# Packing the expert rows into 11 units with 32-column strips, routing logits inside the shared product, and a new order of the work, in a two-layer macaron network on one core

## The chip, the cores and the metric

The kernel runs on one NeuronCore of a Trainium2 chip. The metric is the time of one execution on the device in microseconds (us). The core has four computing engines that run their own instruction streams: TensorE (PE in the profile, with its weight loads as PEld), VectorE (DVE), ScalarE (ACT) and GpSimd (POOL). SyncE (SP) issues most of the DMAs. The engines are tied together by semaphores only.

## The reference

The input is `x` of shape (4, 512, 128) in float32. Six sublayers follow each other, each on a layer norm of the running `x`:

```python
x = x + 0.5 * ffn(ln(x))        # n = 0: y = ln(x) @ sign(W).T
x = x + ssm(ln(x))              # n = 1: complex diagonal recurrence over 512 steps, 64 states
x = x + 0.5 * ffn(ln(x))        # n = 2
x = x + 0.5 * moe(ln(x))        # n = 3
x = x + attention(ln(x))        # n = 4: linear attention, 16 heads, phi(v) = elu(v) + 1
x = x + 0.5 * moe(ln(x))        # n = 5, same weights as n = 3
```

The change lies in the mixture of experts (`moe`): 8 experts, the 2 best for each token, 176 hidden rows in each.

```python
scores = sigmoid(xf @ gate_w.T)                     # (tokens, 8)
_, sel = top_k(scores + expert_bias, 2)
h = relu((xf * score) @ w_up[e].T) ** 2             # 176 rows, bfloat16, for the 2 chosen experts
routed = h @ w_down[e].T
shared = relu(xf @ shared_w_up.T) ** 2 @ shared_w_down.T     # float32, 176 rows
out = sum over the 2 experts of routed + shared
```

## The kernel before, in words

The four batch rows `b` (512 tokens each) are four independent streams. Each stream holds its `x[b]` in SBUF, tokens on partitions, and goes through the six sublayers. The kernel computes all 8 experts for all tokens, and a score of zero removes those that were not chosen.

**A step of the norm.** `stats` and `moments` on VectorE, `root` on GpSimd (variance to the power -0.5), `normalise` (4 instructions on whichever engine the planner picks; the `ffn` sublayers leave it out), `turn` (four 128x128 transposes on TensorE), `evacuate` (PSUM to `xT[b]`).

**The experts.** `gate` makes the logits from `xT` in four products of 8 columns. `gate_exp` (ScalarE) makes exp and plus one. `top2` is a chain of 17 small VectorE instructions, which leaves the scores split into three bfloat16 parts. `score_turn` and `score_evacuate` bring them onto partitions. `spread` copies each score along 128 partitions in PSUM by a product with K=32 rows; one `spread` step does two experts, on two row groups, into two banks. `scale` (VectorE, 128x512) multiplies `xT` with a score. `up` is one 128x512 product per unit. There are 12 units: each pair of experts has 2 units of 128 rows and a third that holds 48 + 48 rows and 32 of padding, made by two products of 64 columns. Each unit has a `relu` (ScalarE or VectorE) and a `square` (GpSimd, VectorE or ScalarE). `down` adds the units into a PSUM bank `y` in groups of three, 4 x 3 products of 128x128 each. `down (n, 0)` is the shared expert, whose hidden rows come from `shared_up` 0 (128 rows) and 1 (the last 48 rows, as two halves of the tokens on 64 partitions each), with `shared_relu` and `shared_square`.

**Banks.** PSUM has 8 banks of 128x512 float32. All results of TensorE go through them. A step that fills a bank waits until the step that takes the bank's earlier content is done.

**Order.** `steps()` lists each stream's steps with their assumed lengths and needs, and `plan()` merges the four streams by list scheduling into one fixed order for each engine before the kernel is built. It also picks the engine of a step that may run on several and the banks. Ranks are the longest way to the end plus hand-set numbers (`BOOST`, `LAYER_BOOST`, `STAGGER`). Each engine then works through its list strictly in order, and at each step waits for the semaphores of its inputs. `WARM` puts two groups of products without use (6 and 8) on TensorE.

In the profile the lines are: `turn` L497, `ffn` L521, `ssm_in` L530, `ssm_out` L541, `gate` L551, `shared_up` L561 and L565, `score_turn` L574, `spread` L585, `up` L595 (whole units) and L599 (the shared third units), `down` L621 and L624 (shared) and L630 (experts), `relu` L761 on ScalarE and L1122 on VectorE, `square` L854 on GpSimd, L766 on ScalarE and L1111 on VectorE, `shared_relu` L752, `scale` L1105, `ssm_sum` L859, `ssm_scan` L1035, `root` L833 to L842, `normalise` L877 on GpSimd, L733 on ScalarE and L1002 on VectorE, `residual` L1011 and L1017, `top2` L1077 to L1093.

Of the kernel before, what the change touches and what calls it, by code (L numbers as in the profile page):

```python
# [23 lines left out]
T = 512  # L24
# [7 lines left out]
PAIRS = E // 2  # L32
UNITS = 3 * PAIRS
# [12 lines left out]
    "up": {"up": PAIRS * 3 * P},  # L46
    "moe": {"gate": E, "bias": E, "shared_up": P + P // 2, "shared_down": 3 * P},
    "down": {"down": PAIRS * 3 * P},
# [19 lines left out]


EVACUATE = {SCALAR: 0.48, VECTOR: 0.6}  # L70
SQUARE = {POOL: 1.1, VECTOR: 0.34, SCALAR: 0.52}
SSM_SUM = {VECTOR: 0.6, POOL: 1.2}
SQUARE_F32 = {POOL: 1.2, VECTOR: 0.6, SCALAR: 0.52}
NORMALISE = {SCALAR: 1.55, VECTOR: 1.05, POOL: 1.8}

RESERVE = {TENSOR: 0.0, SCALAR: 0.0, VECTOR: 0.7, POOL: -1.2, SYNC: 0.0}


def steps():
# [4 lines left out]
    def add(name, arg, engine, us, after=(), fills=(), takes=()):  # L84
        s[name, arg] = ({engine: us}, list(after), list(fills), list(takes))

    def add_any(name, arg, engines, after=(), fills=(), takes=()):
        s[name, arg] = (engines, list(after), list(fills), list(takes))

    def layer_norm(n):  # L90
        for t in range(NT):
            add("stats", (n, t), VECTOR, 0.2, [("residual", n - 1)] if n else [])
        add("moments", n, VECTOR, 0.31, [("stats", (n, t)) for t in range(NT)])
        if n in FFN_LN:

            add("root", n, POOL, 1.24, [("moments", n)])
            add("turn", n, TENSOR, 0.43, [("residual", n - 1)] if n else [], fills=[("xT", n)])
        else:
            add("root", n, POOL, 1.68, [("moments", n)])
            add_any("normalise", n, NORMALISE, [("root", n)])  # L100
            add("turn", n, TENSOR, 0.43, [("normalise", n)], fills=[("xT", n)])
        add_any("evacuate", n, EVACUATE, [("turn", n)], takes=[("xT", n)])

    def residual(n, after):
        add("residual", n, VECTOR, 0.6, [after], takes=[("y", n)])

    def ffn(n):
        layer_norm(n)
        add("ffn", n, TENSOR, 0.86, [("evacuate", n)], fills=[("y", n)])
        add("residual", n, VECTOR, 0.9, [("ffn", n), ("root", n)], takes=[("y", n)])  # L110

    def ssm(n):
        layer_norm(n)
        for i in range(2):
            add("ssm_in", (n, i), TENSOR, 0.86, [("evacuate", n)], fills=[("bu", n, i)])
            add("ssm_rotate", (n, i), VECTOR, 0.6, [("ssm_in", (n, i)), ("tables", 0)], takes=[("bu", n, i)])
        add_any("ssm_sum", n, SSM_SUM, [("ssm_rotate", (n, 0)), ("ssm_rotate", (n, 1))])
        add("ssm_scan", n, VECTOR, 0.6, [("ssm_sum", n)])
        for i in range(2):
            add_any("ssm_back", (n, i), SSM_SUM, [("ssm_scan", n)])  # L120
        add("ssm_out", (n, 0), TENSOR, 0.86, [("evacuate", n)], fills=[("y", n)])
        for i in range(2):
            add("ssm_out", (n, 1 + i), TENSOR, 0.86, [("ssm_out", (n, i)), ("ssm_back", (n, i))])
        residual(n, ("ssm_out", (n, 2)))

    def moe(n):
        layer_norm(n)
        add("gate", n, TENSOR, 0.76, [("evacuate", n)], fills=[("logits", n)])
        add("gate_exp", n, SCALAR, 0.2, [("gate", n)])
        for i in range(2):  # L130
            part = (1, 0.55)[i]
            add("shared_up", (n, i), TENSOR, 0.86 * (1, 0.52)[i], [("evacuate", n)], fills=[("shared", n, i)])
            add_any("shared_relu", (n, i), {e: us * part for e, us in EVACUATE.items()}, [("shared_up", (n, i))],
                    takes=[("shared", n, i)])
            add_any("shared_square", (n, i), {e: us * part for e, us in SQUARE_F32.items()}, [("shared_relu", (n, i))])
        for i in range(TOP2_STEPS):
            add("top2", (n, i), VECTOR, 0.1, [("top2", (n, i - 1)) if i else ("gate_exp", n)],
                takes=[("logits", n)] * (i == TOP2_STEPS - 1))
        add("score_turn", n, TENSOR, 0.21, [("top2", (n, TOP2_STEPS - 1))], fills=[("scoreT", n)])
        add_any("score_evacuate", n, {SCALAR: 0.48, VECTOR: 0.33}, [("score_turn", n)], takes=[("scoreT", n)])  # L140
# [12 lines left out]

    def attention(n):
        layer_norm(n)
        add("query", n, TENSOR, 0.86, [("evacuate", n)], fills=[("q", n)])
        add("query_below", n, SCALAR, 0.48, [("query", n)])
        add("query_exp", n, SCALAR, 0.52, [("query_below", n)])
        add("query_phi", n, VECTOR, 0.6, [("query_exp", n)], takes=[("q", n)])
        for i in range(2):  # L160
            add("key_value", (n, i), TENSOR, 0.86, [("evacuate", n)], fills=[("kv", n, i)])
            add("key_below", (n, i), SCALAR, 0.6, [("key_value", (n, i))])
            add("key_exp", (n, i), SCALAR, 0.3, [("key_below", (n, i))])
            add("key_phi", (n, i), VECTOR, 0.35, [("key_exp", (n, i))], takes=[("kv", n, i)])
        add("sums", n, TENSOR, 0.9, [("key_phi", (n, 0)), ("key_phi", (n, 1))], fills=[("sums", n)])
# [1089 lines left out]
```

## Time and profile before

| quantity | value |
|---|---|
| median of 3 runs | 193.49 us (193.32 to 194.66) |
| the profiled execution, its own time | 193.04 us |
| span of its instructions | 190.9 us |
| TensorE busy, share of the span | 168.7 us, 88% |
| VectorE busy | 155.9 us, 82% |
| GpSimd busy | 140.6 us, 74% |
| ScalarE busy | 116.6 us, 61% |
| granted TensorE clock | 1.00 |

The span runs from the first to the last instruction; the execution's own time is 2.1 us more. Busy time of TensorE includes the pipeline's tail behind each product, so two products that overlap are longer each than the time from one's start to the next's. The page's slices are fortieths of the span, some 4.8 us each, with a digit for the tenths of a slice in which the engine was busy.

### The profile page before, as it was taken

What the parts mean: (1) busy time and instruction counts of PE and PEld (TensorE: products, weight loads), DVE (VectorE), ACT (ScalarE), POOL (GpSimd) and SP (SyncE); (2) the same over time, 40 slices, a digit from 0 to 9 for tenths busy, and PEclk for the clock granted to TensorE, in tenths of its full rate; (3) what the DMA queues carried; (4) which work ended last, traced back from release to release, by engine and by line L of the source; (5) the groups of instructions that cost most, each with busy time, mean ns of one, the idle gap of its engine ahead of it and who ended that gap; (6) DMA issues with size and microseconds to landing.
All of it is one profiled execution on the core that took longest, in us unless ns stands there. A gap on an engine that the chain in (4) does not pass through costs nothing.

```text
span 190.9 us, 3985 instructions
## 1 busy us (share of the span) xinstructions
PE 168.7 (88%) x1256; PEld 115.4 (60%) x1256; DVE 155.9 (82%) x584; ACT 116.6 (61%) x245; POOL 140.6 (74%) x216
## 2 busy tenths in 40 slices
PE   6976678788899989999987999899999999998972
PEld 2863445667777645566555768687975654663551
DVE  0999999899799888679898787697499758869971
ACT  3371150231457598868895594737657779868970
POOL 6328989999997698869981474877647877859980
PEclk9999999999999999999999999999999999999999
DMA  5960000000000000000000000000000000101011
GB/s 161 342 281 0 0 3 0 0 3 0 0 3 2 0 5 0 0 3 0 0 3 0 0 5 0 0 3 0 2 3 3 0 0 3 55 0 58 0 55 58
DMA packets 5252, 5.04 MB, mean 26 GB/s; under 512 B 368, under 2 KB 4592, under 8 KB 5232
## 3 DMA queue, kind: packets, MB, share of 16 engines
q1 hardware_dynamic: 5088, 4.57, 7.1%
q10 hardware_dynamic: 144, 0.22, 0.4%
q8 instruction: 11, 0.18, 0.4%
q14 instruction: 9, 0.07, 0.1%
HBM read 3.74 MB, written 1.05 MB: 25 GB/s over the span
## 4 chain that ended last, share of the span: by engine, by line
PE 55%; POOL 19%; DVE 13%; issue 5%; ACT 4%; DMA 2%; SPq 0%; DVEq 0%; POOLq 0%
PE bank L630 10%; PE bank L595 7%; POOL rstd L840 4%; PE bank L599 4%; PE bank L621 4%; PE bank L624 4%; PE bank L561 4%; PE bank L551 3%; PE bank L585 3%; POOL xn L877 3%; PE bank L649 2%; POOL work L859 2%; POOL work L865 2%; PE bank L672 2%; DVE x L1011 2%
## 5 line engine op out<-in xcount | busy, mean ns | idle before, releaser
L854 POOL TENSOR_TENSOR work<-work 128x512 bf16<-128x512 bf16 x53 | 54.6, 1055 | 20.2 <-ACT work L761 20.0
L761 ACT ACTIVATE work<-bank 128x512 bf16<-128x512 f32 x92 | 48.9, 602 | 10.4 <-PE bank L595 9.6
L1105 DVE TENSOR_TENSOR work<-xT,bank 128x512 bf16<-128x512 f32 x64 | 39.9, 679 | 6.2 <-PE bank L585 6.0
L739 ACT ACTIVATE xT<-bank 128x512 f32<-128x512 f32 x24 | 14.2, 594 | 26.8 <-PE bank L497 26.6
L630 PE MATMUL bank<-down_w,work 128*128 128x128 bf16 x384 | 26.6, 219 | 1.4 <-POOL work L854 1.0
L630 PEld LDWEIGHTS bank<-down_w,work 128*128 128x128 bf16 x384 | 22.6, 98 | 7.4 <-issue 4.7
L991 DVE BATCH_NORM_STATS2 stats<-x 128x6 f32<-128x128 f32 x96 | 24.0, 279 | 0.2
L595 PE MATMUL bank<-work,up_w 128*128 128x512 bf16 x64 | 21.7, 381 | 1.2 <-DVE work L1105 0.9
L877 POOL TENSOR_SCALAR xn<-x,rstd 128x128 f32<-128x128 f32 x44 | 19.2, 450 | 0.9
L840 POOL TENSOR_TENSOR rstd<-rstd,neg_half 128x4 f32<-128x4 f32 x16 | 17.7, 1108 | 1.3
L833 POOL TENSOR_SCALAR rstd<-moments 128x4 f32<-128x4 f32 x24 | 7.6, 315 | 12.4 <-DVE moments L996 11.4
L766 ACT ACTIVATE work<-work 128x512 bf16<-128x512 bf16 x26 | 16.4, 641 | 0.2
L1017 DVE TENSOR_TENSOR x<-x,bank 128x512 f32<-128x512 f32 x16 | 10.9, 682 | 4.8 <-PE bank L630 3.4
L497 PE MATMUL bank<-pack_first,xn 128*128 128x128 f32 x64 | 9.9, 277 | 5.4 <-POOL xn L877 2.8
L599 PE MATMUL bank<-work,up_w 128*64 128x512 bf16 x64 | 13.0, 403 | 0.0
L733 ACT ACTIVATE xn<-x,rstd 128x128 f32<-128x128 f32 x16 | 6.6, 481 | 9.7 <-POOL rstd L842 9.7
L497 PEld LDWEIGHTS bank<-pack_first,xn 128*128 128x128 f32 x64 | 7.2, 141 | 8.8 <-issue 8.4
L848 POOL TENSOR_TENSOR work<-work 128x512 f32<-128x512 f32 (+1 forms) x11 | 10.1, 923 | 2.7 <-ACT work L752 2.7
L521 PE MATMUL bank<-sign_w,xT 128*128 128x128 f32 x64 | 10.1, 316 | 2.2 <-ACT xT L739 2.2
L521 PEld LDWEIGHTS bank<-sign_w,xT 128*128 128x128 f32 x64 | 9.3, 227 | 2.7 <-issue 2.6
L595 PEld LDWEIGHTS bank<-work,up_w 128*128 128x128 bf16 x64 | 6.0, 102 | 7.8 <-issue 4.2
L1011 DVE SCALAR_TENSOR_TENSOR x<-bank,rstd,x 128x128 f32<-128x128 f32 x32 | 9.0, 343 | 2.0 <-POOL rstd L836 2.0
(130 smaller groups left out, 352.4 us busy)
## 6 DMA issues: line engine op xcount, KB each, us to landing
x<-in_u SPq DMA_DIRECT2D x4, 256.0 KB, 4.5
out<-x SPq DMA_DIRECT2D x4, 256.0 KB, 2.3
pack_up<-in_up SPq DMA_DIRECT2D x1, 768.0 KB, 6.7
pack_down<-in_down SPq DMA_DIRECT2D x1, 768.0 KB, 8.3
pack_ssm<-in_ssm SPq DMA_DIRECT2D x1, 320.0 KB, 5.1
pack_moe<-in_moe SPq DMA_DIRECT2D x1, 296.0 KB, 6.9
pack_attention<-in_attention SPq DMA_DIRECT2D x1, 256.0 KB, 8.3
pack_first<-in_first ACTq DMA_DIRECT2D x1, 217.0 KB, 2.8
```

Source lines behind the costliest of these rows:

```text
L497: last = nc.tensor.transpose(y[:, P * t:P * (t + 1)], source[:, t, :], ident)
L521: last = nc.tensor.matmul(y[:, P * t:P * (t + 1)], xT[b][:, P * t:P * (t + 1)], sign_w[:, 0, :], start=True, stop=True)
L595: last = nc.tensor.matmul(y[:], up_w[:, j, part, :], xs[b][:, 2 * j + part, :], start=True, stop=True)
L599: last = nc.tensor.matmul(y[64 * i:64 * (i + 1), :], up_w[:, j, 2, 64 * i:64 * (i + 1)], xs[b][:, 2 * j + i, :], start=True, stop=True)
L630: last = nc.tensor.matmul(y[:, cols], hid[b][:, u, cols], down_w[:, u, :], start=False, stop=(k == PAIRS and u == UNITS - 1), skip_group_c ...
L761: release(nc.scalar.activation(hid[b][:, u, :], y[:], ACT.Relu), b, "up", n, u)
L766: nc.scalar.activation(hid[b][:, u, :], hid[b][:, u, :], ACT.Square).then_inc(done["square"][SCALAR][b], 1)
L840: step[b].done(nc.gpsimd.tensor_tensor(r[:, 2, :], r[:, 0, :], neg_half[:], ALU.pow))
L854: nc.gpsimd.tensor_tensor(h, h, h, ALU.mult).then_inc(done["square"][POOL][b], 1)
L877: last = nc.gpsimd.tensor_scalar(xn[b][:, t, :], x[b][:, t, :], rstd[b][:, 2, t:t + 1], rstd[b][:, 3, t:t + 1], ALU.mult, ALU.add)
L991: nc.vector.bn_stats(stats[b][:, t, :], x[b][:, t, :]).then_inc(stats_done[b], 1)
L1105: release(nc.vector.tensor_tensor(xs[b][:, e, :], xT[b][:], y[:], ALU.mult), b, "score", n, e)
```

## The change

1. **Eleven units.** Each expert's 176 rows are cut into 128 + 32 + 16. The 8 whole units stay. The 32-row parts of four experts make one unit (8 and 9), each in a strip of 32 columns of the array. The 16-row parts of all eight make unit 10: per strip an even expert in its first half and an odd one in its second, added up by two products with zero padding. A new step `up_rest` makes unit 8 from experts 0 to 3 (4 products), and units 9 and 10 after all 8 scales (12 products, two banks). `down` takes the groups (0,1,2), (3,8,4), (5,6,7), (9,10).
2. **The gate in the shared product.** The 8 gate columns are columns 48 to 55 of `shared_up` 1. Its `shared_relu`, now on VectorE only, clamps with a bound for each partition, so that the logit rows pass. `gate` becomes two 128x128 transposes of that result. The half `shared_square` writes to another place and waits for `gate`.
3. **Four score copies at once.** One `spread` step does four experts on four row groups, into four banks.
4. **The order.** `steps()` has other lengths, split into the time that the engine is occupied and the time until the result is there, and per-engine hops. VectorE and GpSimd steps may be marked as users of a shared port, and then do not overlap in the plan. Ranks have many more numbers: one per batch and sublayer, one per kind, one per kind and sublayer. Where the plan sees TensorE idle for over 1 us, products without use are put in for 0.55 of the gap; the fixed second group of `WARM` goes.

```diff
-PAIRS = E // 2
-UNITS = 3 * PAIRS
+UNITS = E * HID // P
+SLIVER = HID - P - GROUP
+LOGITS = REM
+DOWNS = [(0, 1, 2), (3, 8, 4), (5, 6, 7), (9, 10)]
...
-HOP = 0.2
-OWN_HOP = 0.13
-LOOK = 0.04
-STAGGER = [0.0, 5.5, 8.7, 13.5]
-
-BOOST = {"ssm_out": -1, "down": -9, "stats": -6, "turn": -4, "spread": -7, "key_value": -8, "gate": -5,
-         "shared_square": -2, "relu": 11, "up": -4, "residual": 5, "query": -7, "root": 20, "ssm_in": 8,
-         "divide": -2, "ssm_rotate": -1}
-LAYER_BOOST = [-4, -4, 3, -6, -5, -1, 0]
+HOP = {"tensor": 0.11, "scalar": 0.035, "vector": 0.035, "pool": 0.07, "sync": 0.1}
+LOOK = 0.08
...
-EVACUATE = {SCALAR: 0.48, VECTOR: 0.6}
-SQUARE = {POOL: 1.1, VECTOR: 0.34, SCALAR: 0.52}
-SSM_SUM = {VECTOR: 0.6, POOL: 1.2}
-SQUARE_F32 = {POOL: 1.2, VECTOR: 0.6, SCALAR: 0.52}
-NORMALISE = {SCALAR: 1.55, VECTOR: 1.05, POOL: 1.8}
-
-RESERVE = {TENSOR: 0.0, SCALAR: 0.0, VECTOR: 0.7, POOL: -1.2, SYNC: 0.0}
...
+class Cost:
...
+        self.busy, self.done, self.port = busy, busy if done is None else done, port
...
+EVACUATE = act(0.6) | vec(0.68)
+SQUARE = gp(1.05) | vec(0.42, True) | act(0.63)
+SSM_SUM = vec(0.68, True) | gp(1.27)
+SQUARE_F32 = gp(1.1) | vec(0.68, True) | act(0.63)
+HALF_EVACUATE = act(0.39) | vec(0.42)
+HALF_SQUARE = gp(0.62) | vec(0.42, True) | act(0.41)
+NORMALISE = act(1.64) | {VECTOR: Cost(1.04, 1.12, True)} | gp(1.82)
+ROTATIONS = vec(0.68, True) | gp(1.2)
...
+        add("gate", n, pe(0.24), [("shared_relu", (n, 1))], fills=[("logits", n)])
+        add("gate_exp", n, act(0.44), [("gate", n)])
...
+        add("score_turn", n, pe(0.23), [("top2", (n, TOP2_STEPS - 1))], fills=[("scoreT", n)])
+        add("score_evacuate", n, act(0.6) | vec(0.41), [("score_turn", n)], takes=[("scoreT", n)])
+        for h in range(2):
+            add("spread", (n, h), pe(0.42), [("score_evacuate", n)], fills=[("score", n, 4 * h + g) for g in range(4)])
         for e in range(E):
-            if e % 2 == 0:
-                add("spread", (n, e // 2), TENSOR, 0.43, [("score_evacuate", n)], fills=[("score", n, e), ("score", n, e + 1)])
-            add("scale", (n, e), VECTOR, 0.6, [("spread", (n, e // 2))], takes=[("score", n, e)])
-            for u in units(e):
-                add("up", (n, u), TENSOR, 0.21, [("scale", (n, e))], fills=[("up", n, u)])
-                add_any("relu", (n, u), EVACUATE, [("up", (n, u))], takes=[("up", n, u)])
-                add_any("square", (n, u), SQUARE, [("relu", (n, u))])
-        add("down", (n, 0), TENSOR, 1.7, [("shared_square", (n, 0)), ("shared_square", (n, 1))], fills=[("y", n)])
-        for j in range(PAIRS):
-            add("down", (n, j + 1), TENSOR, 0.67, [("down", (n, j))] + [("square", (n, 3 * j + i)) for i in range(3)])
-        residual(n, ("down", (n, PAIRS)))
+            add("scale", (n, e), vec(0.68), [("spread", (n, e // 4))], takes=[("score", n, e)])
+        scaled = [("scale", (n, e)) for e in range(E)]
+        for u in range(E):
+            add("up", (n, u), pe(0.216), [scaled[u]], fills=[("up", n, u)])
+        add("up_rest", (n, 0), pe(0.42), scaled[:4], fills=[("up", n, 8)])
+        add("up_rest", (n, 1), pe(0.85), scaled, fills=[("up", n, 9), ("up", n, 10)])
+        for u in range(UNITS):
+            add("relu", (n, u), EVACUATE, [("up", (n, u)) if u < E else ("up_rest", (n, u // 9))], takes=[("up", n, u)])
+            add("square", (n, u), SQUARE, [("relu", (n, u))])
+        add("down", (n, 0), pe(1.75), [("shared_square", (n, 0)), ("shared_square", (n, 1))], fills=[("y", n)])
+        for j, group in enumerate(DOWNS):
+            add("down", (n, j + 1), pe(0.224 * len(group)), [("down", (n, j))] + [("square", (n, u)) for u in group])
...
-WARM = [(1.3, 6, 0.43), (15.0, 8, 0.22)]
+WARM = [(1.3, 6)]
+PRODUCT_US = 0.22
...
+                if engine in port_free and engines[engine].port:
+                    at = max(at, port_free[POOL if engine == VECTOR else VECTOR])
...
+        if engine == TENSOR and at - engine_free[TENSOR] > GAP:
+
+            kept = sorted(range(BANKS), key=lambda j: bank_free[j])[:len(fills)]
+            spare = [j for j in range(BANKS) if bank_free[j] <= engine_free[TENSOR] and j not in kept]
+            if spare:
+                j, products = spare[-1], int((at - engine_free[TENSOR]) * FILL / PRODUCT_US)
+                order[TENSOR].append((None, "warm", (warmed, products)))
+                bank_of[None, ("warm", warmed)] = (j, turns[j])
+                turns[j] += 1
+                bank_free[j] = engine_free[TENSOR] + products * PRODUCT_US + 2.5 * HOP[TENSOR]
+                warmed += 1
...
-                taken(pe, b, "xT", n)
-                for t in range(NT):
-                    last = nc.tensor.matmul(y[:, E * t:E * (t + 1)], xT[b][:, P * t:P * (t + 1)], c["gate"],
-                                            start=True, stop=True)
+                taken(pe, b, "shared", n, 1)
+                for t in range(2):
+                    cols = slice(P * t, P * (t + 1))
+                    last = nc.tensor.transpose(y[:, cols], shared_hidden(b, 1)[:, cols], ident)
...
-                n, j = arg
+                n, h = arg
                 taken(pe, b, "scoreT", n)
-                banks = [fill(pe, b, "score", n, e) for e in (2 * j, 2 * j + 1)]
-                for e, y in zip((2 * j, 2 * j + 1), banks):
-                    h, g = divmod(e, 4)
+                banks = [fill(pe, b, "score", n, 4 * h + g) for g in range(4)]
+                for g, y in enumerate(banks):
                     rows = slice(GROUP * g, GROUP * (g + 1))
                     filled(nc.tensor.matmul(y[:], pick[rows, h, :], scoreT[b][rows, :], start=True, stop=True),
-                           b, "score", n, e)
+                           b, "score", n, 4 * h + g)
...
+            def up_rest(b, arg):
+
+                n, i = arg
+                units = (8,) if i == 0 else (9, 10)
+                banks = [fill(pe, b, "up", n, u) for u in units]
+                for e in range(4) if i == 0 else range(E):
+                    taken(pe, b, "score", n, e)
+
+                def products(y, w, experts, start, stop):
+                    for g, e in enumerate(experts):
+                        rows = slice(GROUP * g, GROUP * (g + 1))
+                        ins = nc.tensor.matmul(y[rows, :], up_w[:, w, rows], xs[b][:, e, :], start=start, stop=stop)
+                    return ins
+
+                filled(products(banks[0], 8 + i, range(4 * i, 4 * i + 4), True, True), b, "up", n, 8 + i)
+                if i:
+                    products(banks[1], 10, range(0, E, 2), True, False)
+                    filled(products(banks[1], 11, range(1, E, 2), False, True), b, "up", n, 10)
...
+                logits = y[:, 0:2 * P].rearrange("p (t h c) -> p h t c", t=2, h=2)[:, :, :, LOGITS:LOGITS + E]
...
+                if i:
+                    read(dve, b, "logits", n)
...
+                    ins = nc.vector.tensor_scalar(shared_hidden(b, i), y, c["floor"], c["ceiling"], ALU.max, ALU.min)
...
-        rest, pad = w[:, P:], zeros(E, P // 2 - REM, P)
-        rest = np.concatenate([rest, pad], axis=1).reshape(PAIRS, 1, P, P)
-        return np.concatenate([w[:, :P].reshape(PAIRS, 2, P, P), rest], axis=1)
+        whole, groups, rest = w[:, :P], w[:, P:P + GROUP], w[:, P + GROUP:]
+        even, odd = zeros(E // 2, GROUP, P), zeros(E // 2, GROUP, P)
+        even[:, :SLIVER], odd[:, SLIVER:] = rest[0::2], rest[1::2]
+        return whole, groups.reshape(2, P, P), even.reshape(1, P, P), odd.reshape(1, P, P)
...
+        "shared_up": np.concatenate([L1_ffn_shared_w_up.T, L1_ffn_gate_w.T, zeros(P, HALF - REM - E)], axis=1),
```

The numbers in `BOOST`, `FINE` and `STAGGER` are left out here. `RESERVE` becomes a number per engine and sublayer.

## Rows read from the trace of the kernel before

**Rows 1.** The page: busy time of each engine, and its slices.

```profile
PE 168.7 (88%) x1256; PEld 115.4 (60%) x1256; DVE 155.9 (82%) x584; ACT 116.6 (61%) x245; POOL 140.6 (74%) x216
...
PE   6976678788899989999987999899999999998972
...
DVE  0999999899799888679898787697499758869971
```

**Rows 2.** Busy time by stretch: stretch, length, then each engine's busy us.

```profile
0.00:10.00 10.00, 8.36 (x30) 5.72 (x31) 5.63 (x43) 3.38 (x7) 5.23 (x23) 1.00 0.82 259
10.00:50.00 40.00, 29.81 (x185) 22.40 (x185) 38.35 (x166) 13.04 (x24) 33.69 (x47) 1.00 0.07 30
50.00:180.00 130.00, 124.49 (x974) 83.32 (x974) 106.35 (x369) 95.30 (x206) 96.22 (x143) 1.00 0.02 6
180.00:191.00 11.00, 6.07 (x71) 3.96 (x69) 5.62 (x9) 4.86 (x10) 5.46 (x5) 1.00 0.16 49
```

**Rows 3.** Waits from 50 to 180 us: total us, times, longest.

```profile
POOL work L854 <- ACT work L761: 19.0, 13, 4.9
ACT work L761 <- PE bank L595: 9.6, 15, 1.8
PEld bank L599 <- issue: 8.1, 23, 0.6
...
DVE work L1105 <- PE bank L585: 6.0, 9, 2.0
```

**Rows 4.** TensorE in order of time, 56.8 to 58.8 us: start, us.

```profile
56.81 1.03 PE L551 MATMUL bank<-pack_moe,xT 128*128 128x8 f32 x8
57.70 1.10 PE L561 MATMUL bank<-xT,pack_moe 128*128 128x512 f32 x2
```

**Rows 5.** The chain that ended last, 62.5 to 64 us: start, us.

```profile
63.38 0.44 PE bank L497 x4
```

**Rows 6.** TensorE in order of time, 88.5 to 90 us.

```profile
89.06 0.41 PE L599 MATMUL bank<-work,up_w 128*64 128x512 bf16 x2
...
89.39 0.39 PE L585 MATMUL bank<-scoreT,pick 32*128 32x512 bf16 x2
...
89.72 0.84 PE L630 MATMUL bank<-down_w,work 128*128 128x128 bf16 x12
```

**Rows 7.** The chain that ended last, 75 to 86 us.

```profile
75.14 0.43 PE bank L595 x2
...
84.95 0.67 PE bank L630 x12
```

**Rows 8.** Instructions by line and shape: busy us, mean ns, idle before.

```profile
L854 POOL TENSOR_TENSOR work<-work 128x512 bf16<-128x512 bf16 x53 | 54.6, 1055 | 20.2 <-ACT work L761 20.0
L761 ACT ACTIVATE work<-bank 128x512 bf16<-128x512 f32 x92 | 48.9, 602 | 10.4 <-PE bank L595 9.6 <-PE bank L599 0.4
L1105 DVE TENSOR_TENSOR work<-xT,bank 128x512 bf16<-128x512 f32 x64 | 39.9, 679 | 6.2 <-PE bank L585 6.0
...
L1154 DVE SCALAR_TENSOR_TENSOR work<-bank,work 128x256 f32<-128x256 f32 x8 | 3.2, 412 | 2.0 <-ACT work L799 2.0
...
L752 ACT ACTIVATE work<-bank 128x256 f32<-128x256 f32 x8 | 3.1, 385 | 0.0
```

**Rows 9.** Three lines one by one: duration ns min/median/max, first and last start.

```profile
L1035 DVE TENSOR_TENSOR_SCAN work<-decay,work x4: 1214/1222/2102, 28.9 to 46.2; 128x512 f32<-128x512 f32 x4
...
L859 POOL TENSOR_TENSOR work<-work x4: 1264/1272/2049, 27.1 to 44.3; 128x512 f32<-128x512 f32 x4
...
L1111 DVE TENSOR_TENSOR work<-work x17: 409/418/1192, 87.9 to 184.4; 128x512 bf16<-128x512 bf16 x17
```

**Rows 10.** The end in order of time, 180 us on: start, us.

```profile
182.06 4.42 POOL L854 TENSOR_TENSOR work<-work 128x512 bf16<-128x512 bf16 x4 [0.75 <-ACT work L761]
...
185.46 0.83 PE L630 MATMUL bank<-down_w,work 128*128 128x128 bf16 x12 [1.05 <-POOL work L854]
...
187.46 0.69 DVE L1017 TENSOR_TENSOR x<-x,bank 128x512 f32<-128x512 f32 x1 [1.86 <-PE bank L630]
```

More of the change, by code:

```diff
@@ new lines @@
+BOOST = {"stats": -28.17, "moments": -89.94, "root": -30.91, "turn": -58.51, "evacuate": -51.23, "ffn": -110.79,
+         "residual": -22.73, "normalise": 50.02, "ssm_in": 0.59, "ssm_rotate": -150.47, "ssm_sum": -117.16,
+         "ssm_scan": 151.97, "ssm_back": -112.64, "ssm_out": -73.68, "shared_up": -177.27, "shared_relu": 84.93,
+         "shared_square": -54.86, "gate": 69.8, "gate_exp": 58.93, "top2": -47.14, "score_turn": -77.83,
+         "score_evacuate": -33.69, "spread": 109.69, "scale": -36.24, "up": 66.08, "up_rest": -97.01, "relu":
+         85.72, "square": 15.16, "down": -111.69, "query": 89.82, "query_below": -245.93, "query_exp": -61.89,
+         "query_phi": 93.91, "key_value": -30.92, "key_below": 171.25, "key_exp": 105.28, "key_phi": -90.9,
+         "sums": 73.7, "head_mask": -20.68, "apply": 53.61, "den": -270.56, "den_inverse": 21.43, "divide":
+         18.11, "o_turn": 55.0, "o_evacuate": -56.79, "wo": 24.7, "store": -10.4, "signs": 3.47, "sign_means":
+         78.63, "constants": -22.33, "table": -43.55, "table_root": -30.43, "up_weights": -76.89,
+         "shared_weights": 20.49, "down_weights": -40.31, "warm": -106.16}
@@ L79, in steps, with add @@
+TOP2 = [vec(0.345)] + [vec(0.19) for _ in range(TOP2_STEPS - 1)]
 def steps():
     s = {}
-    def add(name, arg, engine, us, after=(), fills=(), takes=()):
-        s[name, arg] = ({engine: us}, list(after), list(fills), list(takes))
-    def add_any(name, arg, engines, after=(), fills=(), takes=()):
+    def add(name, arg, engines, after=(), fills=(), takes=()):
         s[name, arg] = (engines, list(after), list(fills), list(takes))
@@ L127, in moe @@
         layer_norm(n)
-        add("gate", n, TENSOR, 0.76, [("evacuate", n)], fills=[("logits", n)])
-        add("gate_exp", n, SCALAR, 0.2, [("gate", n)])
         for i in range(2):
[L131 to L135, printed above, removed]
+            add("shared_up", (n, i), pe((0.86, 0.64)[i]), [("evacuate", n)], fills=[("shared", n, i)])
@@ L154, in attention @@
+        residual(n, ("down", (n, len(DOWNS))))
     def attention(n):
         layer_norm(n)
[L156 to L159, printed above, removed]
+        add("query", n, pe(0.86), [("evacuate", n)], fills=[("q", n)])
+        add("query_below", n, act(0.6), [("query", n)])
@@ L160, in attention @@
+        add("query_exp", n, act(0.63), [("query_below", n)])
+        add("query_phi", n, vec(0.68), [("query_exp", n)], takes=[("q", n)])
         for i in range(2):
[L161 to L164, printed above, removed]
@@ L219, in way @@
         if key not in tail:
[L220 removed]
+            tail[key] = min(c.done for c in stream[key][0].values()) + max([0.1 + way(k) for k, v in stream.items() if key in v[1]], default=0)
         return tail[key]
[L223 removed]
+    todo, before, rank, layer_of = {}, {}, {}, {}
     for b in range(B):
@@ L287, in plan @@
                 open_steps[k] = None
-        slow = 2 if engine == TENSOR and at < COLD and me[0] is not None else 1
-        engine_free[engine] = end[me] = at + slow * engines[engine]
+        if engine == TENSOR and at - engine_free[TENSOR] > GAP:
[8 more added lines that the diff above has]
+                warmed += 1
+        engine_free[engine] = at + engines[engine].busy
+        end[me] = at + engines[engine].done
+        if engine in port_free and engines[engine].port:
+            port_free[engine] = end[me]
         by[me] = engine
```

230 lines of the change are left out of this document (140 added, 90 removed).

## The prediction

> **What bounds the kernel now.** I read the page's busy times and slices first [rows 1]. They give TensorE 88% and VectorE 82%, but the slices show three stages, and a share of busy time over all of them says little. I therefore took the busy times by stretch [rows 2]. From 10 to 50 us VectorE is busy 38.35 of 40 us and TensorE only 29.81: here the norms and the recurrence of all four streams run side by side, and VectorE sets the pace. From 50 to 180 us TensorE is busy 124.5 of 130 us and VectorE 106.35: here the experts and the attention run, and TensorE sets the pace. The last 11 us are a drain, in which no engine is busy for much over half.
>
> The waits of the middle stretch say the same [rows 3]. GpSimd waits 19.0 us for the relu, ScalarE 9.6 us for `up`, VectorE 6.0 us for the score copies, so the other engines wait for what TensorE feeds. TensorE's own largest idle is "issue", 8.1 us ahead of the 64-column products. The granted clock is 1.00 in every stretch [rows 2], the full level of 2.4 GHz, so nothing is to be had or lost there unless gaps grow.
>
> At the end [rows 10] four squares in a row on GpSimd take 4.42 us, the next `down` group waits 1.05 us for them, and the last residual waits 1.86 us for TensorE. That is an order and an engine choice, not a lack of capacity.
>
> **The work removed from TensorE.** There are 8 expert sublayers (4 streams, 2 each). I count from the start of one group to the start of the next, as busy time includes the tail of the pipeline.
>
> *Gate.* The old one takes 57.70 - 56.81 = 0.89 us [rows 4], times 8 is 7.1 us. The new one is two transposes; four take 0.44 us [rows 5], so two take 0.22, times 8 is 1.8. This gives -5.3 us. The logits' product itself costs nothing, because `shared_up` 1 streams the same tokens against columns that were padding.
>
> *Score copies.* A pair on two row groups takes 89.72 - 89.39 = 0.33 us [rows 6]; 32 pairs are 10.6 us. 16 groups of four follow. If four run as two did, they cost 0.33 each, 5.3 us (-5.3). If the hardware takes them two by two, 0.66 each, nothing is gained (0). I take the new plan's own length, 0.42, which lies nearer to the first end: 6.7 us, -3.9.
>
> *Strips.* A 64-column pair takes 89.39 - 89.06 = 0.33 us [rows 6], 32 pairs are 10.6 us. 32 groups of four 32-column products follow, in 16 steps. If each four run at once, the first of a step costs 0.33 and each later one what a whole product costs in a run, 0.43 / 2 = 0.215 [rows 7]: per sublayer 0.33 + 0.33 + 2 x 0.215 = 1.09, times 8 is 8.7 us (-1.9). If they run two by two, each four costs 0.66: 21.1 us (+10.5). The new plan's lengths are 0.42 and 0.85, 10.2 us (-0.4), and I take that. The eleventh unit thus gives TensorE next to nothing here; strips repay in the next item.
>
> *Down.* One unit less is 4 products in each of 8 sublayers, 32 products of 0.67 / 12 = 0.056 us [rows 7]: -1.8.
>
> Together this is -5.3 - 3.9 - 0.4 - 1.8 = -11.4 us, with ends -14.3 and +3.4. It lies in the stretch where TensorE is the pace, so I count it whole, provided that no other engine becomes the pace.
>
> *A rule against it.* A pair costs 0.33 us where one full product in a run costs 0.215 [rows 6, 7]; some 0.115 us is thus paid beside the streaming. The Trainium skill, TensorEngine Tiling (Array Packing), Key Properties, says that changing the tiling mode drains TensorE. By that rule the toll is one per change of mode, four score copies cost the same as two, and the sum would be 1.4 us better than mine. The rule also warns that the strips bring a third mode, and an interleaved order pays at each border.
>
> **The other engines.** ScalarE and GpSimd lose a relu and a square per sublayer: 8 x 0.602 = 4.8 us and 8 x 1.055 = 8.4 us [rows 8]. I cost that at nothing on the path, as both wait for TensorE in the middle [rows 3]; it becomes worth something in the drain. VectorE gains the 8 half relus that ScalarE did in 0.385 each; the nearest row on VectorE, also 128x256 from PSUM, is 0.412 [rows 8]: +3.3 us. Its load in the middle stretch becomes 109.7 us. At the rate it reached from 10 to 50 us (0.96) this needs 114 us; the stretch would be 130 - 11.4 = 118.6 us. VectorE is therefore just not the pace, with 4 us in hand. The 17 instructions of the router and the 8 scales stay.
>
> *The longer router.* The logits used to need 0.89 us after `evacuate`. Now they need the half shared product (about 0.55 us, an estimate: half of the 1.10 of a full L561 [rows 4]), the relu (0.41 [rows 8]), two transposes (0.22) and two hand-overs between engines (0.2 each, the old plan's length): about 1.6 us, +0.7. While four streams run, another fills it. In the last sublayer of the last stream it is bare: +0.7 (0 to 1.4). The half square now waits for `gate`; behind it on GpSimd or ScalarE stand squares of other streams, and only `down` 0 waits for it, which has the 17 router steps as slack. I cost it at 0; without that cover it is one hand-over, 0.2 us.
>
> *Products without use* go into planned gaps over 1 us for 0.55 of their length. They cost 0 if the real gap is there; if a real gap is absent, TensorE is held up by what was put in. The old fixed group of 8 stood in idle time too, so its removal gives 0. I allow 0 to +3.
>
> **The order.** This is the term that no row prices. What it can win is TensorE's idle time: 10.2 us from 10 to 50, 5.5 us in the middle, 4.9 us at the end [rows 2], 20.6 in all. To win the first part some VectorE work of slow streams must move out of the first 50 us into the middle, where VectorE has 130 - 106.35 = 23.7 us free, and one stream must reach its experts earlier. The new ranks, one per batch and sublayer, allow that; the old ones shifted whole streams only by 5.5 to 13.5 us. The shared-port rule has some ground: the scan on VectorE takes 1.21 to 2.10 us, `ssm_sum` on GpSimd 1.26 to 2.05 us, the squares on VectorE 0.41 to 1.19 us [rows 9]; each such collision costs 0.8 to 0.9. The old lengths were too short (relu on ScalarE 0.48 against 0.602, scale 0.60 against 0.679 [rows 8]), so its order was made for another machine. A fixed order still pays whenever a length is off, on all engines at once. I take -8, two fifths of the idle time, with ends 0 and -16.
>
> **The sum.** The profiled execution took 193.0 us, 2.1 us more than its span, and is 0.45 us below the median of 193.49. 193.0 - 11.4 + 0.7 - 8 = 174.3 us; I forecast 174.5 us, the next half.
>
> **Rivals.**
>
> 1. *The order gives nothing and only the removed work counts*: 193.0 - 11.4 + 0.7 = 182.3 us. For it: VectorE has just 4 us in hand in the middle, so its pace blocks any further gain; the 8 scales of 0.679 us per sublayer are 5.4 us that four copies at once don't shorten [rows 8]. Against it: the first 50 us are VectorE's own limit, and the drain is plainly a matter of order [rows 10]. The Trainium skill, TensorEngine Tiling (Array Packing), PSUM Bottleneck, states this as a rule: tiling speeds up TensorE but not the reading of PSUM. The trace agrees so far: the 64 scales take 39.9 us however their banks are filled [rows 8].
>
> 2. *The order gives nearly all*: -16 in place of -8, 166 us. For it: VectorE's 156 us [rows 1] plus 3 would still fit. Against it: every engine would need over 90% in the middle.
>
> 3. *PSUM banks run out, slower than before.* `spread` now needs four of eight banks at once, and `up_rest` 1 two, while other streams hold theirs. TensorE works strictly in order, so it stands still for all streams until the last of the four is free, and behind it wait `up`, `down` and the turns of the others. At worst each `spread` waits for two more scales, 2 x 0.68 = 1.36 us [rows 8]; 16 times that is 21.8 us, and with no gain from the order the time is 182.3 + 21.8 = 204 us. It decides from 10.7 / 16 = 0.67 us per `spread` without a gain in the order, from 1.17 us with the 8 us. Against it: the plan knows of the banks and can place the step where they are free.
>
> 4. *The strips do not run four at once*: 10.5 + 0.4 = 10.9 us more than in my sum, 185.4 us. Against it: the pair of 64-column products ran at once (0.33 us for two, where two whole ones take 0.43 [rows 6, 7]).
>
> **How the numbers follow.** Forecast case (170 to 179) 0.45; rival 1 (179 to 186) 0.22; rival 2 (162 to 170) 0.15; rival 3 (195 to 206) 0.07; rival 4 0.06; the rest 0.05, small mishaps that leave it near 193. The range 164 to 189 takes in the forecast, rivals 1 and 4 and most of rival 2, and leaves out about 0.15. Within 1% is about what a measurement of this kernel can't tell from no change. Faster by over 1%: 0.45 + 0.22 + 0.15 + 0.06 = 0.88; within 1%: 0.05; slower: 0.07.
>
> **What the new profile would show.** Gate transposes 8 x 2 with some 0.22 us per group; four score copies starting within 0.1 us of each other, and a next group 0.33 to 0.45 us later; 352 `down` products; 88 relus and squares; half relus of about 0.42 us on VectorE. If the order worked: TensorE over 0.8 busy before 50 us, the first gate well ahead of 57 us, VectorE near 0.9 throughout, a drain under 8 us. Rival 1 would show a first stretch like the old one. Rival 3 would show TensorE idle ahead of the score copies, with a VectorE scale as the releaser. Rival 4 would show strip products 0.2 us apart. The prediction is wrong above all if the order's term is: if VectorE saturates (over 0.95 in the middle) while TensorE has idle time, the removed 11 us were not on the path.

## The result and the profile after

The changed kernel takes 182.6 us (median, 181.69 to 183.22) against 193.4 us in the same comparison. The ratio is 0.943, interval 0.940 to 0.946: 10.8 us faster. The forecast was 174.5 us, with a range of 164 to 189. The measured time lies in the range, 8.1 us above the forecast and beside the first rival's 182.3 us. The profiled execution took 181.7 us, 1.8 us more than its span of 179.9.

The page of the changed kernel, busy times and the slices of TensorE and VectorE, for [rows 1]:

```profile
PE 158.6 (88%) x1261; PEld 107.8 (60%) x1261; DVE 148.0 (82%) x573; ACT 109.8 (61%) x231; POOL 144.5 (80%) x225
...
PE   6996488868986798899999999999989999999991
...
DVE  0899998676989899999757953798889989999861
```

TensorE and VectorE show the same shares as before, 88% and 82%. Shares alone would say that nothing happened, because busy times and span fell by about the same part (6.0% and 5.1% against 5.8%). The stretches say more. Busy time by stretch of the changed kernel, for [rows 2], with the middle cut where its drain begins:

```profile
0.00:10.00 10.00, 8.44 (x47) 5.40 (x47) 4.93 (x38) 3.68 (x8) 4.89 (x22) 1.00 0.81 266
10.00:50.00 40.00, 31.10 (x181) 22.21 (x181) 33.99 (x156) 14.61 (x28) 28.77 (x44) 0.96 0.07 27
50.00:170.00 120.00, 113.52 (x965) 76.54 (x965) 104.51 (x374) 87.10 (x188) 105.47 (x157) 1.00 0.02 6
50.00:100.00 50.00, 45.51 (x389) 29.60 (x389) 44.27 (x170) 36.49 (x79) 47.24 (x67) 1.00 0.00 1
100.00:170.00 70.00, 68.02 (x580) 46.94 (x578) 60.24 (x205) 50.61 (x110) 58.23 (x90) 1.00 0.03 9
170.00:180.00 10.00, 5.55 (x75) 3.67 (x72) 4.60 (x8) 4.41 (x9) 5.36 (x6) 0.94 0.18 54
```

The middle is 10 us shorter at about the same density of TensorE (0.95 busy against 0.96). The first 50 us gained nothing: TensorE's 31.1 us from 10 to 50 hold 22 products without use, and VectorE is busy 34.0 us where it was 38.35. The drain, 10 us by this cut, is about as long as before. So the time went where TensorE's work went. The two halves of the middle differ: up to 100 us GpSimd is the busiest engine (47.2 of 50 us, TensorE 45.5), and TensorE sets the pace clearly only from 100 us on (68.0 of 70).

TensorE of the changed kernel in order of time, start and us, for [rows 4 to 7]:

```profile
65.01 0.38 PE L641 MATMUL bank<-pack_first,work 128*128 128x128 f32 x2
65.23 1.02 PE L650 MATMUL bank<-xT,pack_moe 128*128 128x512 f32 x2
...
68.48 0.40 PE L673 MATMUL bank<-scoreT,pick 32*128 32x512 bf16 x4
68.81 0.84 PE L729 MATMUL bank<-down_w,work 128*128 128x128 bf16 x12
...
71.64 0.83 PE L694 MATMUL bank<-work,up_w 128*32 128x512 bf16 x12 [0.22 <-DVE work L1210]
72.40 0.39 PE L681 MATMUL bank<-work,up_w 128*128 128x512 bf16 x1
...
85.17 0.61 PE L681 MATMUL bank<-work,up_w 128*128 128x512 bf16 x2
85.71 0.40 PE L694 MATMUL bank<-work,up_w 128*32 128x512 bf16 x4
86.04 0.39 PE L681 MATMUL bank<-work,up_w 128*128 128x512 bf16 x1
```

From start to next start: the gate's two transposes (L641) take 0.22 us; four score copies (L673) 0.33 us, as long as two did [rows 6]; four strips (L694) 0.33 us; the step with twelve strips 0.76 us. Four tiles do run at once, in both forms.

The last three lines show something that this way of counting leaves out. The two whole products ahead of the strips take 85.71 - 85.17 = 0.54 us, where two in a run take 0.43 [rows 7]. The way into a tiled group costs some 0.1 us as well, and it falls on the product before the group. It was so in the kernel before; this line stands just ahead of the 89.06 of [rows 6]:

```profile
88.75 0.38 PE L595 MATMUL bank<-work,up_w 128*128 128x512 bf16 x1
```

One whole product ahead of the pair takes 0.31 us in place of 0.215. Over all such places the median of this toll is 0.094 us before and 0.096 after.

Four lines of the changed kernel one by one, duration in ns as min/median/max, for [rows 9]:

```profile
L1140 DVE TENSOR_TENSOR_SCAN work<-decay,work x4: 1199/1208/1217, 28.7 to 51.5; 128x512 f32<-128x512 f32 x4
...
L964 POOL TENSOR_TENSOR work<-work x4: 1263/1273/1276, 27.3 to 50.0; 128x512 f32<-128x512 f32 x4
...
L1236 DVE TENSOR_SCALAR work<-bank,pack_moe x8: 529/537/545, 52.8 to 150.9; 128x256 f32<-128x256 f32 x8
...
L943 POOL TENSOR_TENSOR rstd<-rstd,neg_half x16: 1036/1037/2053, 16.3 to 144.9; 128x4 f32<-128x4 f32 x16
```

The long cases of the scan (2102 ns before) and of the sum (2049) are gone. Not all collisions are: one power step of `root` on GpSimd (L943), which ran beside two scans, took 2.05 us in place of 1.04, as one did before (2.08 us). The plan doesn't mark `root` as a user of the port. The half relu with its two bounds takes 0.54 us, not the 0.41 that I took from a row of the same shape.

The end of the changed kernel, start and us, for [rows 10]:

```profile
165.35 10.01 POOL L959 TENSOR_TENSOR work<-work 128x512 bf16<-128x512 bf16 x10 [0.54 <-ACT work L862]
...
176.08 0.69 DVE L1122 TENSOR_TENSOR x<-x,bank 128x512 f32<-128x512 f32 x1 [1.32 <-PE bank L729]
```

Ten squares in a row now stand on GpSimd, up to the last `down` group. In all it does 60 of the 88 squares, where it did 53 of 96; ScalarE does the other 28 and VectorE none, where it did 17.

### The profile page after: what moved, and what is told of

Same layout as the page of the kernel before. It is cut to its first block, busy times and chain, and to the rows that moved or that the text cites. A ratio compares the mean times of both kernels' runs of the same rounds, so it can differ in the third digit from the quotient of the medians.

```text
span 179.9 us, 4012 instructions
## 1 busy us (share of the span) xinstructions
PE 158.6 (88%) x1261; PEld 107.8 (60%) x1261; DVE 148.0 (82%) x573; ACT 109.8 (61%) x231; POOL 144.5 (80%) x225
## 4 chain that ended last, share of the span: by engine, by line
PE 53%; DVE 21%; POOL 12%; issue 7%; ACT 5%; DVEq 0%; POOLq 0%
PE bank L729 9%; DVE work L1210 6%; PE bank L681 5%; PE bank L620 4%; PE bank L720 4%; PE bank L748 3%; PE bank L723 3%; PE bank L694 3%; POOL work L970 3%; PE bank L586 3%; DVE stats L1096 2%; POOL rstd L943 2%; PE bank L786 2%; PE bank L650 2%; PE bank L595 2%
## 5 line engine op out<-in xcount | busy, mean ns | idle before, releaser
L959 POOL TENSOR_TENSOR work<-work 128x512 bf16<-128x512 bf16 x60 | 60.7, 1039 | 5.2 <-ACT work L862 5.1
L862 ACT ACTIVATE work<-bank 128x512 bf16<-128x512 f32 x80 | 42.8, 608 | 10.1 <-PE bank L681 7.9
L1210 DVE TENSOR_TENSOR work<-xT,bank 128x512 bf16<-128x512 f32 x64 | 40.4, 679 | 2.5 <-PE bank L673 2.5
L838 ACT ACTIVATE xT<-bank 128x512 f32<-128x512 f32 x22 | 13.1, 599 | 28.3 <-PE bank L586 28.1
L729 PE MATMUL bank<-down_w,work 128*128 128x128 bf16 x352 | 24.3, 219 | 0.2 <-POOL work L959 0.2
L729 PEld LDWEIGHTS bank<-down_w,work 128*128 128x128 bf16 x352 | 21.0, 98 | 5.0 <-issue 2.6
L943 POOL TENSOR_TENSOR rstd<-rstd,neg_half 128x4 f32<-128x4 f32 x16 | 17.6, 1103 | 1.3
L936 POOL TENSOR_SCALAR rstd<-moments 128x4 f32<-128x4 f32 x24 | 5.9, 245 | 14.8 <-DVE moments L1101 13.9
L832 ACT ACTIVATE xn<-x,rstd 128x128 f32<-128x128 f32 x20 | 8.2, 482 | 9.8 <-POOL rstd L945 9.8
L620 PE MATMUL bank<-xT,pack_ssm 128*128 128x512 f32 x16 | 9.0, 677 | 3.1 <-ACT xT L838 3.1
L970 POOL TENSOR_TENSOR work<-work,rot 128x512 f32<-128x512 f32 x8 | 9.3, 1176 | 1.4 <-DVE work L1140 1.4
L694 PE MATMUL bank<-work,up_w 128*32 128x512 bf16 x128 | 9.7, 384 | 0.4 <-DVE work L1210 0.2
L595 PE MATMUL bank<-ones_b,mean_b 128*128 128x512 bf16 x30 | 8.7, 433 | 1.4 <-POOL mean_b L920 1.4
```

Source lines behind the costliest of these rows:

```text
L620: filled(nc.tensor.matmul(y[:], b_w[:, i, :], xT[b][:], start=True, stop=True), b, "bu", n, i)
L694: ins = nc.tensor.matmul(y[rows, :], up_w[:, w, rows], xs[b][:, e, :], start=start, stop=stop)
L729: last = nc.tensor.matmul(y[:, cols], hid[b][:, u, cols], down_w[:, u, :], start=False, stop=(k == len(DOWNS) and u == UNITS - 1), skip_gr ...
L862: release(nc.scalar.activation(hid[b][:, u, :], y[:], ACT.Relu), b, "up", n, u)
L943: step[b].done(nc.gpsimd.tensor_tensor(r[:, 2, :], r[:, 0, :], neg_half[:], ALU.pow))
L959: nc.gpsimd.tensor_tensor(h, h, h, ALU.mult).then_inc(done["square"][POOL][b], 1)
```

## The experiments

Two theories. A: the removed TensorE work is the whole gain, and the order gives nothing. B: the order gives a good part and something else takes it back. The first four runs test the changed kernel.

**The gate's time put back, order frozen.** The plan is untouched; only products are added within a step.

```diff
-                for t in range(2):
-                    cols = slice(P * t, P * (t + 1))
+                for t in range(2 * GATE_TIMES):          # GATE_TIMES = 4
+                    cols = slice(P * (t % 2), P * (t % 2 + 1))
```

> The order of every engine's work, the banks and the engine choices are those of the changed kernel, frozen. Only the gate step issues its two transposes four times over (8 in place of 2), so TensorE gets back the 0.66 us per expert sublayer that the old gate took: 8 x 0.66 = 5.3 us. Theory A, TensorE is the pace of the expert stretch: nearly all returns, 187 to 188 us against 182.6. Theory B, the fixed order's waits between engines are the pace and TensorE has slack: a third or less returns, 182.6 to 184.4.

Measured 186.8 us, ratio 0.9645 (0.959 to 0.970): 4.2 of the 5.3 us return, 0.8 of them, just short of theory A.

**The gate's and the copies' time put back, order frozen.** As above, and in `spread`:

```diff
+                for g, y in list(enumerate(banks)) * 2:
+                    rows = slice(GROUP * g, GROUP * (g + 1))
+                    nc.tensor.matmul(y[:], pick[rows, h, :], scoreT[b][rows, :], start=True, stop=True)
```

> As e1_gate_back, and each group of four score copies is issued three times in place of once, still before its banks are declared full. TensorE gets back 5.3 us from the gate and 16 x 2 x 0.215 = 6.9 us from the copies, 12.2 us in all, in the frozen order. Theory A (TensorE is the pace): 193.5 to 195 us, so the work removed from TensorE explains the whole difference to the kernel before. Theory B (waits): below 187.

Measured 192.8 us, ratio 0.995 (0.992 to 0.998): 10.2 of 12.2 us return, also just short of theory A. TensorE work that is added to the new order is paid at 0.8 us per us, and with most of the old work back the new order is hardly better than the old one (0.7 us). The test has a limit: the order was searched for less work, and is kept while work is added to it.

**Fewer products without use.**

```diff
-                order[TENSOR].append((None, "warm", (warmed, products)))
+                order[TENSOR].append((None, "warm", (warmed, 2)))
```

> The four groups of products without use that the plan puts into gaps have 2 products each in place of 3, 18, 4 and 4; order and banks frozen. Theory A, they keep TensorE's clock up: the slow stretch after 20 us (granted clock 0.67 from 20 to 25 us in the changed kernel) starts earlier or lasts longer, and the time rises by 1 us or more. Theory B, they don't do their work, as the clock falls in spite of the 18 products: within 0.5 us. Theory C, they hold TensorE up: 0.5 to 1 us faster.

Measured 182.7 us, ratio 0.941 (0.936 to 0.945): no difference. Stretches of the changed kernel first, then of this one (length, each engine's busy us, granted clock):

```profile
15.00:20.00 5.00, 1.88 (x11) 0.81 (x8) 4.66 (x36) 1.65 (x4) 3.78 (x9) 1.00 0.00 0
20.00:25.00 5.00, 4.22 (x12) 2.56 (x12) 4.86 (x30) 2.25 (x5) 2.94 (x6) 0.67 0.02 3
25.00:30.00 5.00, 4.12 (x23) 2.71 (x22) 4.96 (x11) 2.19 (x6) 2.87 (x4) 0.99 0.00 0
```

```profile
15.00:20.00 5.00, 0.48 (x3) 0.51 (x4) 4.66 (x35) 1.65 (x4) 3.73 (x9) 0.63 0.00 0
20.00:25.00 5.00, 4.22 (x8) 1.79 (x7) 4.89 (x29) 2.13 (x5) 2.94 (x6) 0.50 0.00 0
25.00:30.00 5.00, 4.22 (x20) 3.06 (x19) 4.02 (x10) 2.13 (x5) 2.90 (x4) 0.85 0.01 3
```

Without 16 of the 18 products the clock is at its lower level (1.2 GHz) for some 10 of these 15 us, in place of some 3 within 20 to 25 us, and the time is the same. VectorE is nearly full there (4.7 and 4.9 of 5 us up to 25 us), so a slower TensorE costs nothing. Theory A of this run's expectation was right on the clock and wrong on the time.

**The port rule off.**

```diff
-        self.busy, self.done, self.port = busy, busy if done is None else done, port
+        self.busy, self.done, self.port = busy, busy if done is None else done, False
```

> The changed kernel with the rule off that keeps marked steps of VectorE and GpSimd from overlapping in the plan; ranks and lengths stay, the order is planned anew. Theory A, the rule avoids collisions that cost 0.8 to 0.9 us each: the maxima of the scan, the sum on GpSimd and the squares on VectorE return to about twice their medians, and the time rises by 2 to 5 us. Theory B, collisions are rare or lie beside other work: within 1 us of the changed kernel, or faster, as two engines are no longer kept apart.

Measured 186.4 us, ratio 0.959 (0.954 to 0.964): 3.8 us slower. Two lines of this kernel, duration in ns:

```profile
L1140 DVE TENSOR_TENSOR_SCAN work<-decay,work x4: 1207/1212/2274, 30.4 to 53.4; 128x512 f32<-128x512 f32 x4
```

```profile
L1216 DVE TENSOR_TENSOR work<-work x6: 410/838/1218, 148.2 to 177.0; 128x512 bf16<-128x512 bf16 x6
```

Part of the collisions is back. One scan takes 2.27 us, and three of the six squares on VectorE take over 1.1 us (median 0.84, where it was 0.42 in [rows 9]); the changed kernel has no square on VectorE at all. The sum on GpSimd, which I expected to double, doesn't: its longest is 1.28 us. The order is another one too, so how much of the 3.8 us is due to the collisions isn't shown.

**The new work with plain ranks.** All tuned rank numbers go; the reserves, not shown, go back to those of the kernel before.

```diff
+STAGGER = [[0.0] * 7, [5.5] * 7, [8.7] * 7, [13.5] * 7]
+BOOST, FINE = {}, {}
```

> The changed kernel with the measured lengths, the hand-over times and the shared-port rule, but with all tuned rank numbers gone: ranks are the longest way to the end less a delay per stream of 0, 5.5, 8.7 and 13.5 us as in the kernel before, and its two reserves. Theory A, the rank numbers carry nothing: 182 to 184 us. Theory B, the tuned rank numbers carry the order: 190 to 194 us, so that without them the removed work is paid back in full.

Measured 193.4 us, ratio 0.998 (0.996 to 1.000). The removed work and the measured lengths together gain nothing in an order that doesn't suit them. The kernel before had hand-set numbers in `BOOST` and `LAYER_BOOST`, and these plain ranks have none. So this isn't the new work in an order as good as the old one; that kernel was not run, and what it would take stays open.

**The old work in a newly searched order.** The kernel before, with the new planner around its own steps.

```diff
+                add("up", (n, u), pe(0.33 if u % 3 == 2 else 0.216), [("scale", (n, e))], fills=[("up", n, u)])
```

> The kernel before with all of its work (12 units, the gate of its own, score copies in pairs), but ordered by the new planner: measured lengths, hand-over times, the shared-port rule, and rank numbers found for this work by a search from the changed kernel's numbers. Theory A, the order adds nothing and the removed work is the whole gain: 192 to 194 us. Theory B, a new order is worth several us by itself and the parts do not add up, because a good order hides part of the removed work: 184 to 188 us.

Measured 204.3 us, ratio 1.055 (1.050 to 1.060). Neither theory: my plan was faulty. It let a third unit follow the scale of the odd expert alone, while the products wait for both. TensorE stood still ahead of them; these two rows of its waits (total us, times, longest) have L838 for the third units' products:

```profile
PEld bank L838 <- issue: 18.2, 23, 3.2
...
PE bank L838 <- DVE work L1344: 10.8, 14, 2.7
```

I mended this one need, and searched anew:

```diff
-[("scale", (n, e))], fills=
+[("scale", (n, e))] + [("scale", (n, e - 1))] * (u % 3 == 2), fills=
```

> As e5_old_work_new_order (the kernel before with all of its work, measured lengths, the shared-port rule, searched rank numbers), with one need added that e5's plan lacked: a third unit's two products wait for the scales of both its experts, not of the odd one alone. In e5 TensorE stood still ahead of these products. Theory A, the order adds nothing and the removed work is the whole gain: 192 to 194 us. Theory B, a good order is worth several us on the old work too: 185 to 189 us. Theory C, e5's 204 us had another cause than the lacking need: over 195.

Measured 193.3 us, ratio 0.998 (0.996 to 1.000), as the kernel before. Its stretches:

```profile
10.00:50.00 40.00, 30.46 (x154) 20.64 (x154) 30.85 (x141) 13.81 (x26) 26.03 (x37) 0.87 0.07 29
50.00:180.00 130.00, 125.46 (x984) 86.03 (x983) 106.66 (x387) 103.29 (x226) 105.89 (x156) 1.00 0.01 4
```

From 50 to 180 us TensorE has 125.5 us of work, as in the kernel before (124.5, [rows 2]). The order did not help. Its first stretch is worse (VectorE 30.9 of 40 us), so a better order of the old work may exist.

**The gate cheap or double in the old frozen order.**

```diff
-                    last = nc.tensor.matmul(y[:, E * t:E * (t + 1)], xT[b][:, P * t:P * (t + 1)], c["gate"],
+                    last = nc.tensor.matmul(y[:, E * t:E * (t + 1)], ones_b[:, P * t:P * (t + 1)], mean_b[:, 0:E],
```

> The kernel before in its own frozen order, with the four products of the gate made in bfloat16 from constants in place of float32 from the tokens, so the router's logits are constants: the gate's TensorE time falls from 0.89 to about 0.22 us, as the changed kernel's does, 5.3 us in all. Theory A, TensorE was the pace of the old expert stretch too: 188 to 190 us against 193.4. Theory B, the old order's waits were the pace: 192 us or more.

```diff
-                for t in range(NT):
+                for t in list(range(NT)) * 2:
```

> The kernel before in its own frozen order, its gate products issued twice: TensorE gets 8 x 0.89 = 7.1 us more. In e10_cheap_gate_old_order some 6 us less brought 2.0 us. If TensorE work counts in the old order as it does in the new one (0.8 of it), this gives 199 us; if the old order's waits cover it both ways, 195 to 196 us; work added may count for more than work removed, as it fills the slack first.

The first kernel leaves the tokens out of the router's logits, so it serves for its time alone. Cheap: 191.5 us, ratio 0.989 (0.985 to 0.993). The four products start 25 ns apart and cost some 0.12 us in place of 0.89, so 6.2 us of TensorE's work went and 2.0 (1.4 to 2.9 by the interval) came back, a third. Double: 203.2 us, ratio 1.052 (1.043 to 1.061). Its four executions took 201.3, 201.7, 204.7 and 204.7 us, so the 7.1 us of work cost 8.0 us in two of them and 11.2 in the others, all above the 199 us of a slope of 0.8. In the profiled one, of 201.3 us, the clock also fell while TensorE was the pace:

```profile
165.00:170.00 5.00, 5.00 (x31) 2.40 (x28) 2.58 (x12) 3.51 (x8) 4.03 (x4) 0.66 0.00 0
```

A clock of 0.66 over 5 us is worth up to 1.7 us, so the added work itself cost 6.3 to 8.0 us there, 0.9 to 1.1 us per us. In this frozen order the gate's work taken out brought a third of its length, and put in it was paid about in full. Taking work out of the new order was not tried.

**More search on the new work.** Only the rank numbers differ. Two stages of one search:

> The changed kernel with the same work and lengths, and rank numbers found by a further search from its own. Theory A, the plan follows the chip so closely that a slightly better plan is a slightly faster kernel: 0.5 to 1.5 us faster, 181 to 182 us. Theory B, what is left between plan and chip is noise of the order: anything from 181 to 185.

> The changed kernel with the same work and lengths and rank numbers from the same search as e9_more_search, run on until it found no better; the plan is another 0.4 us shorter. If plan and chip go together, 179.5 to 180.5 us; if what is left is noise of the order, 180 to 184.

Measured 180.4 us, ratio 0.931 (0.927 to 0.936), and 179.9 us, ratio 0.929 (0.926 to 0.932): faster than both kernels. Stretches of the second:

```profile
10.00:50.00 40.00, 33.79 (x192) 23.66 (x192) 36.92 (x159) 14.87 (x29) 30.55 (x43) 0.91 0.07 26
50.00:170.00 120.00, 114.98 (x982) 77.29 (x984) 105.14 (x375) 88.78 (x191) 104.13 (x156) 1.00 0.02 6
170.00:178.00 8.00, 3.40 (x52) 2.39 (x47) 2.58 (x4) 2.31 (x5) 3.42 (x4) 0.83 0.23 68
```

The stretches differ from the changed kernel's in the first one, where VectorE is at 36.9 us in place of 34.0, and in the drain, which is shorter. TensorE's 33.8 us from 10 to 50 in place of 31.1 are for the greater part its lower clock (0.91 against 0.96). That is where I had expected the order's 8 us; more search got 2.7 of them, but the change had not.

## Why the prediction was right or wrong

**What bounds the kernel**: half right. I called TensorE the pace of the middle. For added work that holds in both orders (0.8 us per us in the new one, 0.9 to 1.1 in the old one). But the sum needs the other direction, and there the old order returned only a third of what was taken out, though TensorE was busy 96% of the stretch. Here the density of one engine told that work put on it is paid, not that work taken from it brings time.

**The removed work**: right in mechanism, too small in size. The gate is as worked out (0.22 us). The score copies cost 0.33 us a group, which was the end I did not choose: -5.3 in place of -3.9. The strips cost 0.33 + 0.76 = 1.09 us per sublayer, again the first end: -1.9 in place of -0.4. The sum is -14.3 us where I took -11.4. My slip was to compare two measures: the plan's own lengths (0.42 and 0.85) are 0.33 and 0.76 with the 0.09 us of the way in, while I had counted the old pairs without it. The Trainium skill, TensorEngine Tiling (Array Packing), Key Properties, says that changing the tiling mode drains TensorE. By that rule four copies cost as much as two, and the trace agrees: 0.33 us. The way into a mode, which I had left out on both sides, adds to the gain: TensorE passes from the full array into a tiled group 53 times before and 34 times after, and 19 x 0.095 us is 1.8 us. The removed work is thus some 16 us.

**The other engines**: the half relu is 0.54 us, +1.0 us on VectorE beyond my +3.3; no run isolates what it costs, nor the +0.7 of the longer router. The squares' relief did not come about, since the new order gave GpSimd 60 of them. Its load in the middle rose to 105.5 of 120 us, from 96.2 of 130. Whether it holds TensorE back from 50 to 100 us, where it is the busiest engine, no run tests.

**The order**: this is the step that failed. "I take -8, two fifths of the idle time" was not there. None of its four signs came clearly: TensorE was busy 0.78 from 10 to 50 us and partly with products without use, VectorE 0.85 there and 0.87 in the middle, the drain took some 10 us, and the first gate started at 53.7 us. I had set that gate against 57 us, but that was the second one; the first had started at 52.2. These lines are the first gate of the kernel before and of the changed one:

```profile
52.16 1.03 PE L551 MATMUL bank<-pack_moe,xT 128*128 128x8 f32 x8
```

```profile
53.65 0.38 PE L641 MATMUL bank<-pack_first,work 128*128 128x128 f32 x2
```

With 12.2 of some 16 us put back in the frozen new order the time is 192.8 us; the order has then next to nothing of its own.

But the first rival's reading, that only the removed work counts, isn't right either, and its number was met by chance. With the removed work at its measured size, that rival gives 193.0 - 16.0 + 0.7 = 177.7 us, 4.9 below the measured time: too small a removal, counted whole, came out at the right place. The removed work with plain ranks gives 193.4, the old work in a searched order 193.3, and only the new work in the searched order 182.6. This fits an order that turns removed work into time: a factor, where I had added a term. How the 10.8 us split between the two has then no answer. What stays open: the search for the old work was mine and shorter, so 193.3 is an upper bound for it. And 193.4 isn't the price of a missing search alone, as the plain ranks lack even the old hand-set numbers.

**The banks, the strips one by one**: rivals 3 and 4 are excluded. TensorE's waits ahead of the score copies for steps that free banks (scales and relus) are 0.9 us in all, and ahead of the strips for relus 1.1 us. The four starts of a group of copies lie within 13 ns, those of a group of strips within 23. The 64 scales take 40.4 us, against 39.9 [rows 8], so four copies at once don't shorten them, as the first rival said; my remark that this held "however their banks are filled" rested on pairs alone.

**The products without use** cost nothing, as forecast, and bring nothing.

So the time lies in the range by the range's width. My own case (170 to 179) didn't come, and rival 1's (179 to 186, chance 0.22) did, for reasons that are only in part its own.

## What to carry to other kernels

With a fixed order on several nearly full engines, the price of removed work must be taken with the order: test it by adding and by removing work in a frozen order, and expect the two slopes to differ (about 1 and 0.3 in the old order here). Adding alone doesn't tell what removing brings. A plan is as good as its list of needs: one left out went with a loss of 11 us, as much as the whole change gained. Before a length from the source is set against one from a trace, find out what each of them contains, here the way into the group.

## What the runs showed of the hardware

- Four 32-row tiles, and four 32-column tiles, start some 3 ns apart (2 to 16) and cost 0.33 us a group for 512 columns up to the next full-array product, of which 0.22 is one streamed product. Further groups in the same mode cost 0.22 each. The product ahead of the group takes some 0.095 us longer too, in both kernels.
- VectorE and GpSimd slow each other at times. In the kernel before a scan on VectorE took 2.10 us in place of 1.21 beside `ssm_back` on GpSimd, and two squares took 1.07 and 1.19 us in place of 0.41 beside squares on GpSimd. In the changed kernel a power step on GpSimd took 2.05 us in place of 1.04 beside scans.
- TensorE's clock at its lower level for some 10 us cost no time where VectorE was nearly full.
